# Input transposes ahead of the bias products, and unread bf16 products on TensorE in two places of a post-norm attention and expert layer

**Profile.** The page is one execution under the profiler, slowest core; times in us unless marked ns, Lnnn a source line. Parts: engine busy times, 40 slices in busy tenths (PEclk is TensorE's granted clock), DMA queues, the critical chain, the costliest instruction groups (busy, mean ns, idle before and its releaser), DMA issues.

```text
span 619.3 us, 12382 instructions
## 1 busy us (share of the span) xinstructions
PE 503.4 (81%) x2976; PEld 393.4 (64%) x2976; DVE 450.4 (73%) x2249; ACT 361.7 (58%) x868; POOL 337.2 (54%) x369
## 2 busy tenths in 40 slices
PE   4889999999999999999984159979988178988630
PEld 3667777777777777768763047767766167766520
DVE  2669788988889888898888336767775178777870
ACT  2456887766667665676652016666766066787740
POOL 0010215745557455575666751777777326767775
PEclk9999999999999999999998567989999678888755
DMA  6800001000010000110001464555332144555210
GB/s 174 257 1 3 1 1 37 32 23 23 32 35 32 23 22 32 36 36 23 28 32 37 123 146 102 157 145 132 100 100 60 35 122 138 141 139 152 80 42 1
DMA packets 54678, 43.84 MB, mean 71 GB/s; under 512 B 10826, under 2 KB 48410, under 8 KB 54609
## 3 DMA queue, kind: packets, MB, share of 16 engines
q1 hardware_dynamic: 45392, 25.98, 16.0%
q0 software_dynamic: 9216, 17.07, 8.4%
HBM read 22.73 MB, written 22.35 MB: 73 GB/s over the span
## 4 chain that ended last, share of the span: by engine, by line
PE 51%; DVE 17%; issue 10%; POOL 7%; ACT 5%; DMA 5%; SPq 3%; ACTq 1%; POOLq 0%; DVEq 0%
PE value_sum L566 9%; PE turned L546 8%; PE scores L468 4%; PE scores L470 4%; PE scores L469 4%; POOL out_dram L455 4%; POOL partial_rows L455 3%; DMA partial_rows<-row_out,row_in 3%; PE work L575 3%; PE scores L693 3%; DVE raw_max L963 2%; PE value_sum L468 2%; PE value_sum L693 2%; PE value_sum L470 2%; PE value_sum L469 2%
## 5 line engine op out<-in xcount | busy, mean ns | idle before, releaser
L419 POOL DMA_INDIRECT routed_rows<-x,place x128 | 124.5, 973 | 62.1 <-issue 34.4
L455 POOL DMA_INDIRECT out_dram<-row_out,row_in x80 | 78.8, 984 | 48.3 <-ACT row_out L874 24.3
L455 POOL DMA_INDIRECT partial_rows<-row_out,row_in x80 | 78.8, 985 | 41.5 <-issue 21.9
L755 ACT ACTIVATE probs<-scores,minus_max 128x1024 f32<-128x1024 f32 x64 | 71.6, 1120 | 32.6 <-DVE minus_max L965 32.0
L963 DVE TENSOR_REDUCE raw_max<-scores 128x1 f32<-128x1024 f32 x64 | 78.0, 1220 | 13.5 <-PE scores L470 13.3
L854 ACT ACTIVATE normed<-scores,row_rstd 128x128 f32<-128x128 f32 x160 | 45.7, 369 | 62.4 <-DVE row_rstd L1263 60.3
L1274 DVE BATCH_NORM_STATS2 row_stats<-scores 128x6 f32<-128x128 f32 x160 | 44.6, 292 | 46.0 <-PE scores L693 46.0
L766 ACT COPY pT<-turned 128x512 f32<-128x512 f32 x64 | 37.4, 585 | 69.5 <-PE turned L546 69.0
L864 ACT ACTIVATE actT<-turned,g_cols 128x128 f32<-128x128 f32 x160 | 60.5, 465 | 17.7 <-PE turned L707 17.3
L546 PE MATMUL turned<-ident,probs 128*128 128x128 f32 x512 | 66.6, 273 | 2.5 <-ACT probs L755 2.5
L546 PEld LDWEIGHTS turned<-ident,probs 128*128 128x128 f32 x512 | 59.2, 141 | 12.6 <-ACT probs L755 5.5
(11 more groups left out here) (225 smaller groups left out, 1177.6 us busy)
## 6 DMA issues: line engine op xcount, KB each, us to landing
row_in<-routed_rows SPq DMA_DIRECT2D x160, 66.0 KB
partial_in<-partial_rows SPq DMA_DIRECT2D x80, 64.0 KB
x_tok<-in_L_attn_x_dram SPq DMA_DIRECT2D x8, 512.0 KB, 4.4
routed_rows<-pad_row SPq DMA_DIRECT2D x32, 66.0 KB, 1.9
routed_rows<-x,place POOLq DMA_INDIRECT x128, 2.3
partial_rows<-row_out,row_in POOLq DMA_INDIRECT x80
out_dram<-row_out,row_in POOLq DMA_INDIRECT x80
partial_rows<-pad_row SPq DMA_DIRECT2D x16, 64.0 KB
```

The lines of the kernel that those rows point to most:

```text
L419: pool.indirect_dma_start(routed[s], bass.IndirectOffsetOnAxis(ap=place[rows_buffer(C)][:, t, s:s + 1], axis=0), x1[rows_buffer(C)][:, t, ...
L455: pool.indirect_dma_start(target, bass.IndirectOffsetOnAxis(ap=index, axis=0), row_out[g % OUT_BUFFERS][:, t, :], None, bounds_check=size ...
L755: act.activation(probs[s % 2][:], scores[s % 2][:].rearrange("p a b -> p (a b)"), ACT.Exp, bias=minus_max[:, s % 2:s % 2 + 1], accum_out=t ...
```

**Starting point.**

| what | us |
|---|---|
| median of 3 runs | 619.68 (618.05 to 620.3) |
| profiled execution | 621.07, its span 619.3 |
| TensorE busy, of the span | 503.4 (81%) |
| VectorE, ScalarE, GpSimd busy | 450.4, 361.7, 337.2 |

**Task.**

```python
q, k, v = (einsum('bsd,ed->bse', x, w) + b for w, b in ...)
attn = softmax(einsum('bqd,bkd->bqk', q, k) / sqrt(128))
a = einsum('bsd,ed->bse', attn @ v, w_out) + b_out
x = layernorm(x + a)
probs = softmax(x @ Wr + br); topk_w, topk_idx = top_k(probs, 2); topk_w /= sum(topk_w)
h = gelu(layernorm(x @ W1[e] + b1[e]) * g1[e] + be1[e])       # for each chosen expert e
y = sum(topk_w * (h @ W2[e] + b2[e]))
out = layernorm(x + y)
```

**Modification.** Two semaphores are added, and the biases of query and key and the router's weight now signal one of their own, which bq_cols alone waits for; bv_cols is made later, after the first maximum. GpSimd fills a 128 x 512 bf16 tile, warm_rows, with 0.5. TensorE multiplies it ten times ahead of the weight product and six times behind it, into a bank of scores that is not read, and 24 times into a bank of turned between the table's products and the wait for the table. The input transposes now stand ahead of the bias products.

```diff
--- before.py
+++ after.py
@@ -89,6 +89,7 @@
 
         bias_parts = sb("bias_parts", [3, 2 * E, D], BF16)
         ones_h = sb("ones_h", [P, P], BF16)
+        warm_rows = sb("warm_rows", [P, 512], BF16)
         weights = sb("weights", [P, 2, E, H])
         g_rows = sb("g_rows", [E, 2, H])
         g_cols = sb("g_cols", [P, 2, E])
@@ -233,6 +234,7 @@
              "in_turned inT_ready hidden_ready row_var_ready scale_ready normed_ready norm_turned "
              "actT_ready result_ready result_taken final_ready").split()]
         dve_chain = sem("dve_chain")
+        query_consts_in, warm_ready = sem("query_consts_in"), sem("warm_ready")
         pad_in, part_pad_in = [sem(f"pad_in{s}") for s in range(2)], sem("part_pad_in")
 
         SETUP_DVE = 9
@@ -292,9 +294,10 @@
             sp.dma_start(w_rows[0][:], w_q).then_inc(weights_in, 16)
             sp.dma_start(w_rows[1][:], w_k).then_inc(weights_in, 16)
             sp.dma_start(x_tok[0][:], x_v[0]).then_inc(x_in[0], 16)
-            for dst, b in ((bq, b_q), (bk, b_k), (bv, b_v)):
-                sp.dma_start(dst[:], b.rearrange("(d a) -> d a", a=1)).then_inc(consts_in, 16)
-            sp.dma_start(wr_sb[:], w_r).then_inc(consts_in, 16)
+            for dst, b in ((bq, b_q), (bk, b_k)):
+                sp.dma_start(dst[:], b.rearrange("(d a) -> d a", a=1)).then_inc(query_consts_in, 16)
+            sp.dma_start(wr_sb[:], w_r).then_inc(query_consts_in, 16)
+            sp.dma_start(bv[:], b_v.rearrange("(d a) -> d a", a=1)).then_inc(consts_in, 16)
             sp.dma_start(bout_bc[:], b_out.rearrange("(a d) -> a d", a=1).to_broadcast([P, D])).then_inc(consts_in, 16)
             sp.dma_start(br_bc[:], b_r.rearrange("(a d) -> a d", a=1).to_broadcast([P, E])).then_inc(consts_in, 16)
             sp.dma_start(w_rows[2][:], w_v).then_inc(weights_vo_in, 16)
@@ -380,6 +383,7 @@
 
         @block.gpsimd
         def _(pool):
+            pool.memset(warm_rows[:], 0.5).then_inc(warm_ready, 1)
             pool.iota(iota_i[:, 0:P], [[1, P]], base=0, channel_multiplier=0).then_inc(iota_done, 1)
             pool.iota(iota_i[:, P:P + 1], [[1, 1]], base=0, channel_multiplier=1).then_inc(iota_done, 1)
             pool.memset(minus_half[:], -0.5).then_inc(pool_const, 1)
@@ -469,9 +473,11 @@
                 pe.matmul(dst, a_hi, b_lo, start=False, stop=False)
                 return pe.matmul(dst, a_lo, b_hi, start=False, stop=stop)
 
-            def products_setup():
-                pe.wait_ge(weights_in, 32)
-                pe.matmul(work[:, 0:D], w_rows[0][:], w_rows[1][:], start=True, stop=True).then_inc(setup_pe, 1)
+            def products_setup(step):
+                if step == 0:
+                    pe.wait_ge(weights_in, 32)
+                    pe.matmul(work[:, 0:D], w_rows[0][:], w_rows[1][:], start=True, stop=True).then_inc(setup_pe, 1)
+                    return
                 pe.wait_ge(setup_dve, 1)
                 pe.matmul(value_sum[:, 0:1], w_rows[1][:], bq[:], start=True, stop=True)
                 pe.matmul(value_sum[:, 1:2], w_rows[0][:], bk[:], start=True, stop=True)
@@ -639,12 +645,21 @@
                     if n == 0 and j < 4:
                         values_setup(j)
 
-            products_setup()
+
+            pe.wait_ge(warm_ready, 1)
+            for _ in range(10):
+                pe.matmul(scores[1][:, 0, :], warm_rows[:, 0:P], warm_rows[:], start=True, stop=True)
+            products_setup(0)
+            for _ in range(6):
+                pe.matmul(scores[1][:, 0, :], warm_rows[:, 0:P], warm_rows[:], start=True, stop=True)
             pe.wait_ge(ident_ready, 1)
-            for i in range(PROJECTIONS):
-                if i == 4:
-                    pe.wait_ge(setup_dve, 3)
-                project(0, i)
+            project(0, 0)
+            project(0, 1)
+            products_setup(1)
+            project(0, 2)
+            project(0, 3)
+            pe.wait_ge(setup_dve, 3)
+            project(0, 4)
             pe.wait_ge(proj_taken, 4)
             score(0)
             for n in range(NB):
@@ -671,6 +686,9 @@
             for i in range(4):
                 mm = pe.matmul(work[0:1, i * P:(i + 1) * P], tile_cols[:, i:i + 1], ident[:], start=True, stop=True)
             mm.then_inc(table_pe, 1)
+
+            for _ in range(24):
+                pe.matmul(turned[:, 0, :], warm_rows[:, 0:P], warm_rows[:], start=True, stop=True)
             pe.wait_ge(table_ready, 1)
             pe.wait_ge(expert_in, 16 * 3)
             first_registers = expert_registers(pe, "first")
@@ -900,8 +918,7 @@
             sync()
             dve.tensor_scalar(ident[:], column[:], partition[:, 0:1], None, ALU.is_equal).then_inc(ident_ready, 1)
             then(dve.memset(wx[:], 0.0))
-            dve.wait_ge(consts_in, 96)
-            then(dve.tensor_scalar(bv_cols[:], ones[:], bv[:, 0:1], None, ALU.mult))
+            dve.wait_ge(query_consts_in, 48)
             dve.tensor_scalar(bq_cols[:], ones[:], bq[:, 0:1], None, ALU.mult).then_inc(setup_dve, 1)
             dve.wait_ge(wqk_hi_ready, 1)
             dve.scalar_tensor_tensor(out=wqk_lo[:], in0=work[:, 0:D], scalar=SCALE, in1=wqk_hi[:].bitcast(F32),
@@ -1138,7 +1155,8 @@
             project(0, 3)
             project(0, 4)
             maximum(0)
-
+            dve.wait_ge(consts_in, 48)
+            then(dve.tensor_scalar(bv_cols[:], ones[:], bv[:, 0:1], None, ALU.mult))
             then(dve.tensor_scalar(before[:], column[:], partition[:, 0:1], None, ALU.is_gt))
             then(dve.memset(picked_h[:], 0.0))
             for s in range(2):
```

**After the run.** Run time went down by 1.1%.

| | us |
|---|---|
| before, median of 6 runs | 618.24 (617.16 to 620.3) |
| with the change, median of 6 runs | 612.7 (610.79 to 614.14) |
| ratio | 0.9892, 95% interval 0.9873 to 0.9911 |
| profiled execution | 614.14, its span 612.2 |

Measured again on another chip the ratio was 0.9867 (0.9844 to 0.9890). The kernel is about 1.1 to 1.3% faster: the medians lie 5.5 us apart here and 8.6 us there (620.15 and 611.51), and the two profiled executions 7.1 us (spans of 619.3 and 612.2).

A forecast was written before the change was run, and what follows sets the result against it. TensorE, busy almost throughout to 330 us, was taken to pass prologue gains on unchanged, and GpSimd's partial writes to pace the first half after the table. Sum: 619.7 - 5 (prologue) - 2.5 (table) = 612.2 us, range 605.5 to 617.5.

The forecast's parts named there:

- Moving the transposes takes away little alone, about 1 us: Prologue: with transposes ahead of bias products, transposes start near 8.5 and project(0, 2) near 12.2, not 13.0: about 1 us.
- The unread products raise the clock near 6 us, up to 8 us in all, count 5, for the clock may fall again: Prologue: work up to the first scores at almost twice the pace, up to 8 us sooner in all, 5 counted.
- the fast pace of the kernel before was put at 25.5 us: Prologue of the kernel before: TensorE's fast pace shows only from about 25.5 us, after 512-column passes every 0.43 us.
- The fear: Prologue: narrow products and short waits between can let the clock fall again, so 5 us counted of up to 8.
- The 24 products at the table delay nothing and are worth 2.5 us: Table: they start near 349.1, last 10.2 us cold, end before the rows at 359.90; 2.5 us counted.
- both cold stretches: Expert products at 362 to 366 and 373 to 380: removing the first worth about 2 us, both 6; 2.5 counted.
- An earlier first result moves the whole first half, as GpSimd's writes set its pace: Expert stage, first half: GpSimd's 80 partial writes of 985 ns, 1.27 us apart, set the pace; an earlier start moves all.

**Why the prediction was right, and which of its terms were not.**

The forecast was 612.2 us, 7.5 below 619.7, and the measurement 612.7. The sum came out because two errors cancelled, which is luck: the prologue (the work up to the first softmax) gave 7 us, not 5, and the products at the table gave nothing, not 2.5. The 7 us are the difference of two profiled executions; the medians lie 5.5 us apart on the first chip and 8.6 on the second, so the agreement within 0.5 us is partly chance in that way too.

**The main cause.** TensorE sets the pace of the prologue. It starts its real work sooner, because the input transposes no longer stand behind the bias products and these no longer wait for constants that they do not use, and it does the work at 2.4 GHz, because the unread products (16 products on a constant tile whose results nothing uses) raise the clock first. The first transposes of probabilities start at 17.64 us in place of 24.71, and from then to 330 us TensorE is busy nearly all the time, so the 7.07 us reach the point where TensorE turns the table of expert tiles (7.22 earlier) and the end (the last output write 7.05 earlier). With all unread products taken away and the order kept, the kernel took 616.95 us, 0.9933 (0.9908 to 0.9957) of the time before; with those of the prologue put back, and none at the table, 612.37 us, 0.9857 (0.9834 to 0.9879). So order and clock carry about half each. The order's half includes the separate semaphore for the constants of query and key. The bias products start at 7.58 us with it and no unread products, and at 8.78 to 9.02 us in the three kernels that kept the wait for all six constants. The two were not run apart.

**"Moving the transposes takes away little alone, about 1 us": wrong.** Alone, with the semaphore, it moved the first transposes of probabilities from 24.71 to 20.84 us, 3.87 sooner. The prediction costed the order with the unread products in front of it, which hold the transposes until 7.94; without them the transposes start at 5.85, as soon as x lands. The share of one part has to be costed without the other.

**"The unread products raise the clock near 6 us, up to 8 us in all, count 5, for the clock may fall again": right.** Beside the 1 us for the transposes this leaves 4 for the clock. The clock rose between 5.98 and 7.94 us, and it did not fall through the narrow products or the waits of up to 1.45 us. The first transposes of probabilities came 3.2 us sooner by it (20.84 to 17.64), and 4.4 us sooner in the kernel with none at the table (16.46). So the 4 was about right, and what made 7 us of the 5 was the order. One reading was slightly off and changed nothing: the fast pace of the kernel before was put at 25.5 us, but its eight transposes from 24.71 already take 1.20 us in place of 1.95. The fear was real in another kernel: with the 16 products in the old order, the waits of 2.19 us for the constants and 0.96 us for the low part of the transposed input came after them, the granted clock was 0.50 from 12 to 21 us, and the kernel took 617.45 us, a ratio of 0.9950 (0.9925 to 0.9975). In the changed kernel the separate semaphore takes away the first wait and the order most of the second, and that is their second use; which of the two waits matters was not tested. That idle TensorE starts at the lower clock and that its own activity lifts it is what the Trainium skill says too (TensorE: Matmul & The Clock Gate, "What's actually happening"); the traces here agree: the first passes run 0.43 us apart in the kernel before and 0.23 apart once the unread products have run.

**"The 24 products at the table delay nothing and are worth 2.5 us": they delay nothing and are worth nothing.** Alone on the kernel before they made 0.9994 (0.9981 to 1.0007). The step that failed: the prediction allowed that they may raise the clock and end sooner than the 10.2 us of the cold pace, but not that the clock falls again in the idle time that this leaves. They raise it, are over some 7 us after their start, and leave TensorE idle for 3.97 us, in which the clock falls to 0.50. The first expert products take 2.08 us, as before. The price was too high as well: both cold stretches were to be worth 6 us, and with 42 products, which took both away, the first partial write came 2.4 to 3.7 us sooner after the first rows (22.0 us, against 24.4 and 25.7 in two executions of the changed kernel), and the median time was 0.5 us below that with none at the table.

**"An earlier first result moves the whole first half, as GpSimd's writes set its pace": right for this change, not without limit.** First to last partial write are 101.8 us apart before and after. With 42 products at the table the clock held and the first write came sooner, but the writes then took 103.6 us: TensorE waited 6.09 us for rows that the sync engine fetches only behind 32 writes of padding. The time was 611.89 us against 612.37 with no products at the table, not told apart by their intervals. That the padding writes are the reason is read from the order of the queue and the timeline; it was not tested by moving them.

**What to carry to other kernels.**

Work that only keeps TensorE busy paid here where real work that TensorE itself limits followed at once. Its length has to be counted at both paces, since it shortens itself once the clock is up. A gap of 4 us behind it gave all of it back here, and waits of 2.19 and 0.96 us, 2 us of work apart, a part of it. Before adding it, remove the waits that follow, and look at which transfer or queue comes next if the engine is sooner.

**What the runs showed of the hardware that was not expected.**

- The first rise of the clock took very different times of steady work. In the prologue before, TensorE worked without a gap from 13.0 to 24 us and its passes were still 0.43 us apart; with the new order and no unread products they were so until 20 us, from a start at 5.85. In both the work holds a stretch of 3.3 us with products of only 18 or 36 columns (15.73 to 19.0 and 11.86 to 15.12). Bf16 products of 512 columns on a constant tile, from a start at 1.31, had the clock up earlier: in two of five profiled executions within the first ten, which took 3.77 and 4.08 us in place of 4.45, and in three within the six behind, so between about 4 and 7.5 us (an estimate from these lengths). What in the work makes the difference is open. With the unread products in the old order the clock took from 11.73 to 21.3 us to come back.
- The granted clock of the records reads 1.00 from the start of the span although the passes run at the 1.2 GHz pace (1.00 from 13 to 24 us in the kernel before, with passes 0.43 us apart). From its first fall on it fits the pace (0.50 from 12 to 21 us in the kernel with the unread products in the old order, with passes 0.43 us apart). Ahead of that fall the time from start to start of equal passes tells the pace.
- The same six unread products took 2.12, 1.66, 1.65, 1.46 and 1.46 us in five profiled executions of four kernels with the same work on TensorE up to there. The Trainium skill has the number of slow products at a start vary from run to run (TensorE: Matmul & The Clock Gate, "What's actually happening"), and these agree: the clock rose at another of the sixteen from one execution to the next.
